# A graph-attention layer: W1's high part meets both halves of h2 in one 512-column matmul, and VectorE adds the halves

## What was changed

`fc1` multiplies W1's high part with h2's high and low parts side by side, in one matmul of 512 columns; the product of W1's low part still goes to the first 256 columns. VectorE adds the two halves of the bank into `m_in` with one `tensor_reduce`, gelu reads `m_in`, and the next `fc1` waits for that addition in place of gelu. For the blocks 8, 9 and 15 of a tile one more of the four sign chunks is made by ScalarE, one fewer by VectorE.

```diff
-        return range(1 if n == 0 or n == 1 and b < 3 or b in (3, 4, 5) else 2, 4)
+        return range(1 if n == 0 or n == 1 and b < 3 or b in (3, 4, 5, 8, 9, 15) else 2, 4)
...
+        m_in = sb("m_in", [P, 2, 256], F32)
...
-            def gelu(m, p, h, of=turn[:, 0, :]):
-
-                act.wait_ge(fc1_done, 16 * m + (8 * p + h + 1))
-                act.activation(m_f[:, h % 2, :], of[:, 0:256], ACT.Gelu, bias=c1[:, h:h + 1])
-                act.activation(m_h[:, h % 2, :], of[:, 0:256], ACT.Gelu, bias=c1[:, h:h + 1])\
+            def gelu(m, p, h):
+
+                act.wait_ge(fc1_added, 16 * m + (8 * p + h + 1))
+                act.activation(m_f[:, h % 2, :], m_in[:, h % 2, :], ACT.Gelu, bias=c1[:, h:h + 1])
+                act.activation(m_h[:, h % 2, :], m_in[:, h % 2, :], ACT.Gelu, bias=c1[:, h:h + 1])\
                    .then_inc(gelu_done, 1)
...
                 if not (m == 0 and p == 0 and h == 0):
-                    pe.wait_ge(gelu_done, 16 * m + (8 * p + h - free))
+                    pe.wait_ge(fc1_added, 16 * m + (8 * p + h - free))
                 for c in range(KC):
                     w, wl = w1h[:, c, P * h:P * h + P], w1l[:, c, P * h:P * h + P]
-                    pe.matmul(to[:, 0:256], w, h2h[:, p, c, :], start=(c == 0), stop=False)
-                    pe.matmul(to[:, 0:256], w, h2l[:, p, c, :], start=False, stop=False)
+                    pe.matmul(to.rearrange("p (v i) -> p v i", v=2), w, h2[:, :, p, c, :], start=(c == 0), stop=False)
                     mm = pe.matmul(to[:, 0:256], wl, h2h[:, p, c, :], start=False, stop=(c == KC - 1))
...
+            def add_fc1(m, p, h, of=turn[:, 0, :]):
+
+                nth = 16 * m + 8 * p + h
+                dve.wait_ge(fc1_done, nth + 1)
+                if nth > 1:
+                    dve.wait_ge(gelu_done, nth - 1)
+                dve.tensor_reduce(m_in[:, h % 2, :], of.rearrange("p (v i) -> p i v", v=2), AX_X, ALU.add)\
+                   .then_inc(fc1_added, 1)
...
+                def add_fc1_of(j):
+                    if j < 8 and halves > 1:
+                        add_fc1(n - 2, 1, j)
+                    if j >= 8 and halves > 0:
+                        add_fc1(n - 1, 0, j - 8)
+
+                if j:
+                    add_fc1_of(j - 1)
                 if j == 0 and halves > 1:
                     low_m(n - 2, 0, 7)
...
                 if j == 15:
+                    add_fc1_of(15)
                     sum_parts(n)
...
+                add_fc1(m - 1, 1, j, of=turn[:, j % 2, :])
                 low_m(m - 1, 1, j)
...
+                add_fc1(m, 0, j, of=turn[:, j % 2, :])
                 low_m(m, 0, j)
...
+                add_fc1(m, 1, j, of=turn[:, j % 2, :])
                 low_m(m, 1, j)
```

More of the change, by code:

```diff
@@ L304, in gat_layer @@
         fc1_done = sem("fc1_done")
+        fc1_added = sem("fc1_added")
         gelu_done = sem("gelu_done")
@@ L710, in _ @@
                     move_h2(m, 0, j - 6, of=acc[:, 2 + j % 2, :])
-                gelu(m - 1, 1, j, of=turn[:, j % 2, :])
+                gelu(m - 1, 1, j)
             for j in range(8):
@@ L714, in _ @@
                     move_h2(m, 1, j - 5, of=acc[:, 2 + j % 2, :])
-                gelu(m, 0, j, of=turn[:, j % 2, :])
+                gelu(m, 0, j)
             for j in range(8):
-                gelu(m, 1, j, of=turn[:, j % 2, :])
+                gelu(m, 1, j)
         @block.tensor
```

## The program it belongs to

```python
h   = layernorm(x, ln1_g, ln1_b)
Wh  = h @ W                                   # 8192 x 64
e   = leaky(f_src[:, None] + f_dst[None, :])  # slope 0.2
att = softmax(where(adj > 0, e, -9e15), axis=1)
x   = x + (att @ Wh) @ fc_w.T + fc_b
h2  = layernorm(x, ln2_g, ln2_b)
m   = gelu(h2 @ fc1_w.T + fc1_b, exact)       # 8192 x 1024
out = x + m @ fc2_w.T + fc2_b
```

## Where the time went without the edit

| what | value |
|---|---|
| time, median of 3 (lowest to highest) | 1682.09 us (1677.98 to 1683.96) |
| time of the profiled execution | 1674.35 us |
| its span in the profile | 1672.4 us |
| TensorE matmul busy | 1627.4 us (97%), granted clock 0.991 |
| VectorE busy | 1251.8 us (75%) |
| ScalarE busy | 1200.9 us (72%) |
| from 800 to 900 us: TensorE, VectorE, ScalarE busy | 100.00, 77.10, 74.47 us |
| from 1600 us to the end (72 us): the same | 63.06, 25.91, 19.17 us |

### Profiler output for the unedited kernel

One profiled execution on the slowest core, in us unless ns is written; L12 is line 12 of the kernel. 1 busy time (PEld: TensorE's weight loads), 2 busy tenths in 40 slices (PEclk: granted clock), 3 DMA queues, 4 the chain that ended last, 5 costly groups with the idle time before them and its releaser, 6 DMA issues.

```text
span 1672.4 us, 34521 instructions
## 1 busy us (share of the span) xinstructions
PE 1627.4 (97%) x14155; PEld 1501.3 (90%) x14155; DVE 1251.8 (75%) x2371; ACT 1200.9 (72%) x1534; POOL 73.8 (4%) x173
## 2 busy tenths in 40 slices
PE   9977899999999999999999999999999999999988
PEld 9967789999999999999999999999999999999977
DVE  6778788786787778786777778786777778786642
ACT  3879988777777777777777777777777777777322
POOL 2210000000000000000000000000000000000000
PEclk9998899999999999999999999999999999999999
DMA  9999998888888888989888889889889889887010
GB/s 233 242 248 266 230 256 209 196 199 215 206 209 204 204 203 211 199 197 213 207 206 206 202 200 213 200 197 212 207 206 205 205 197 215 201 196 188 27 38 26
DMA packets 173358, 330.23 MB, mean 197 GB/s; under 512 B 19088, under 2 KB 19344, under 8 KB 171152
## 3 DMA queue, kind: packets, MB, share of 16 engines
q1 hardware_dynamic: 104720, 202.14, 49.8%
q10 hardware_dynamic: 68352, 125.86, 33.8%
q0 software_dynamic: 128, 0.03, 0.0%
HBM read 311.14 MB, written 16.81 MB: 196 GB/s over the span
## 4 chain that ended last, share of the span: by engine, by line
PE 89%; DMA 3%; DVE 3%; ACT 2%; SPq 1%; issue 1%; ACTq 0%; POOL 0%; DVEq 0%; POOLq 0%
PE acc L805 19%; PE acc L807 19%; PE turn L849 7%; PE turn L851 7%; PE turn L850 7%; PE rowp L860 7%; PE rowp L861 7%; PE rowp L862 7%; DMA adj_ring<-in_adj 3%; PE rowp L744 2%; PE turn L838 2%; PE turn L726 1%; PE turn L828 1%; PE turn L829 1%; ACT byte_ring L606 1%
## 5 line engine op out<-in xcount | busy, mean ns | idle before, releaser
L805 PE MATMUL acc<-uv,edges 128*128 128x195 bf16 x4096 | 741.4, 251 | 20.9 <-DVE edges L1100 13.7
L807 PE MATMUL acc<-uv,signs 128*128 128x195 bf16 x4032 | 726.8, 250 | 0.0
L805 PEld LDWEIGHTS acc<-uv,edges 128*128 128x128 fp8e4 x4096 | 407.0, 99 | 82.6 <-issue 64.0
L606 ACT ACTIVATE byte_ring<-adj_ring 128x2048 int8<-128x2048 int32 x238 | 451.0, 1895 | 29.6 <-DVE edges L1071 21.6
L615 ACT ACTIVATE signs<-srows,sd_tab 128x512 int8<-128x512 f32 x552 | 434.7, 866 | 20.6 <-PE acc L807 20.6
L807 PEld LDWEIGHTS acc<-uv,signs 128*128 128x128 fp8e4 x4032 | 399.2, 99 | 1.0
L646 ACT ACTIVATE m_f<-turn,c 128x256 f32<-128x256 f32 x256 | 121.1, 473 | 361.3 <-PE turn L851 361.3
L849 PE MATMUL turn<-h,w1h 128*128 128x256 f32 x1024 | 302.7, 296 | 1.9 <-DVE h L1199 1.9
L851 PE MATMUL turn<-h,w1l 128*128 128x256 f32 x1024 | 289.2, 282 | 0.0
L850 PE MATMUL turn<-h,w1h 128*128 128x256 f32 x1024 | 288.7, 282 | 0.0
L1204 DVE TENSOR_TENSOR m_l<-m_f,m_h 128x256 fp32r<-128x256 f32 x256 | 107.6, 420 | 172.1 <-ACT m_h L647 172.1
(11 more groups left out here) (138 smaller groups left out, 1546.3 us busy)
## 6 DMA issues: line engine op xcount, KB each, us to landing
adj_ring<-in_adj SPq DMA_DIRECT2D x480, 256.0 KB, 4.2
adj_ring<-in_adj ACTq DMA_DIRECT2D x472, 256.0 KB, 5.3
xnext<-in_x SPq DMA_DIRECT2D x32, 512.0 KB, 7.1
out_rows<-xrows SPq DMA_DIRECT2D x32, 512.0 KB, 5.6
adj_ring<-in_x SPq DMA_DIRECT2D x28, 256.0 KB, 10.3
uv<-in_adj SPq DMA_DIRECT2D x24, 256.0 KB, 12.7
adj_more<-in_adj SPq DMA_DIRECT2D x24, 256.0 KB, 14.8
adj_last<-in_adj SPq DMA_DIRECT2D x24, 256.0 KB, 14.6
```

The lines of the kernel that those rows point to most:

```text
L606: act.activation(byte_ring[:, i % BYTES, :].bitcast(I8), adj_at(16 * n + i), ACT.Sign, scale=-1.0, bias=0.5)\
L805: pe.matmul(acc[:, s, 0:PART], eb[:, (b // 4) % 2, b % 4, P * s:P * s + P, k], uv[:, c, 0:PART], start=(c == 0), stop=(c == NT - 1), skip_ ...
L807: mm = pe.matmul(acc[:, s, PART:2 * PART], sign_bytes(16 * n + b, FP8)[:, P * s:P * s + P, k], uv[:, c, PART:2 * PART], start=False, stop= ...
```

## Measured

The kernel now needs 0.71% more time.

The changed kernel takes 1691.27 us (median of 7, 1687.95 to 1693.71) against 1679.96 us for the kernel before (median of 7): ratio 1.0071, 95% interval 1.0053 to 1.0089. It is 11 us slower.

A forecast was written before the change was run, and what follows sets the result against it. TensorE was taken to set the pace, with VectorE having slack in the steady tiles. The terms -8 + 6 + 6 + 2 = +6 us gave 1688 us, 8 times in 10 between 1675 and 1708.

The forecast's parts named there:

- the term for the end: Last 24 slots: addition in series before gelu, behind add_attention and normalise2 in VectorE's order; estimated 6 us lost.
- The matmul saving of 8 us: fc1 on TensorE: merging two 256-column matmuls into one of 512 saves 0.008 us, 1024 times, about 8 us.
- The stall of 0.4 us a tile: Border of two tiles: next fc1 waits for the addition after attention_rows; 0.4 us, 14 times, 6 us, much uncertainty.
- The 2 us in the first tile with a perceptron: First tile with a perceptron, where VectorE also splits the weights: estimated 2 us lost.

## Review

### Why the total came near and the term for the end did not

**The main cause.** The change is slower because of the slots behind the last attention, 24 of them, in which TensorE has no attention matmuls left to do while VectorE's addition lengthens its way to fc2. With the change in these slots alone the kernel was 0.63% slower than the one before (1689.68 us); with these slots and the one before them undone, and the change kept everywhere else, it was level (1675.95 us, ratio 0.9998). The stretch from the fc1 of the last attention slot to the end took 89.6 us before, 103.0 us with the change and 89.5 us with the end undone. It is the addition and not the wide matmul: with the addition alone this stretch took 102.6 us, with the wide matmul alone 88.9.

**How the chain grew.** Eight of these slots also carry, for the last tile, add_attention (the attention's output added to x, and the statistics of the second layernorm), normalise2 (scaling by them) or low_h2 (the low part of h2). In two of them VectorE's timeline of the kernel before reads (start us, duration us, engine, line, operation; in brackets the idle time and what ended it), with ScalarE's first gelu instruction:

```profile
1602.14 0.42 DVE L1204 TENSOR_TENSOR m_l<-m_f,m_h 128x256 fp32r<-128x256 f32 x1 [2.85 <-ACT m_h L647]
...
1605.04 0.55 DVE L1193 TENSOR_SCALAR work<-xrows,mv,rstd 128x512 f32<-128x512 f32 x1 [0.93 <-POOL rstd L500]
1606.31 0.42 DVE L1204 TENSOR_TENSOR m_l<-m_f,m_h 128x256 fp32r<-128x256 f32 x1 [0.72 <-ACT m_h L647]
...
1605.43 0.47 ACT L646 ACTIVATE m_f<-turn,c 128x256 f32<-128x256 f32 x1 [3.33 <-PE turn L851]
```

and of the changed kernel:

```profile
1614.44 0.43 DVE L1214 TENSOR_TENSOR m_l<-m_f,m_h 128x256 fp32r<-128x256 f32 x1 [0.97 <-ACT m_h L649]
...
1617.34 0.55 DVE L1194 TENSOR_SCALAR work<-xrows,mv,rstd 128x512 f32<-128x512 f32 x1 [0.94 <-POOL rstd L502]
1617.81 0.68 DVE L1209 TENSOR_REDUCE m_in<-turn 128x256 f32<-128x512 f32 x1
1619.46 0.42 DVE L1214 TENSOR_TENSOR m_l<-m_f,m_h 128x256 fp32r<-128x256 f32 x1 [0.97 <-ACT m_h L649]
...
1618.52 0.51 ACT L648 ACTIVATE m_f<-m_in,c 128x256 f32<-128x256 f32 x1 [4.12 <-DVE m_in L1209]
```

From low_m (the low part of gelu's result) to low_m it took 4.17 us before and 5.02 us after, 0.85 us more. Before, gelu started as soon as fc1 was done, 0.39 us after the start of normalise2's last instruction (L1193), and low_m came 1.27 us after that start. Now VectorE must add first, gelu starts only then, VectorE idles 0.97 us for it, and low_m comes 2.12 us after. The Trainium skill, TensorE: Matmul & The Clock Gate, section "Architectural detail: the array is 16× 32×32, not 1× 128×128", calls VectorE's queue a strict FIFO. The trace agrees: nothing of VectorE's later work runs in the 0.97 us. Of the 0.85 us the addition and the step to gelu are 0.71, gelu 0.06, and the place of the addition behind normalise2 at most the remaining 0.08. So in such a slot an earlier place had little to win. With the additions ahead of the statistics and of the other work the first wait for low_m fell from 4.4 to 3.3 us, but the end took 109.8 us (ratio 1.0142), because then the statistics waited up to 2.23 us for fc1.

**The step that was mis-sized: 6 us at the end.** The prediction put the addition in series before gelu, which is right, and priced the end at 6 us. It measured 13.4 us in the traces. By stretches of TensorE's timeline it is 5.6 us in the first slots, 3.3 us in each of the two rounds of add_attention and low_h2, and 1.2 us in the rest. Two things were missed. In the first slots the addition delays sum_parts (the sums of a tile's attention), attention_rows (the attention's output, made of them) stands ahead of the next addition, and fc2 waits 4.4 us for low_m instead of 1.5. In the six microseconds after that wait the granted clock is 0.50, and the matmuls of 512 columns start 0.43 us apart instead of 0.23, for another 2.5 us (one fc1 and one fc2 took 2.56 and 2.72 us against 1.40 and 1.39). With only the addition ahead of sum_parts left, the end was 92.7 us, 3.2 above the kernel without it. And the lengthened chain is paid in low_h2's slots too, not in the four of add_attention alone. In the slots with nothing but fc1 and fc2 the addition costs TensorE nothing: a pair takes 1.40 + 1.39 us in the changed trace and 1.43 + 1.39 in the one before.

**The matmul saving of 8 us was right.** The prediction took it from the distance between starts, not from durations. The wide matmul alone brought the period of a tile from 93.95 to 93.40 us: 0.55 us over 64 merged pairs, 8.5 ns each, and 0.56% of the time (0.9944). The durations, 296 and 282 ns for two narrow matmuls against 410 for the wide one, would have promised 168 ns a pair. The Trainium skill, TensorE: Matmul & The Clock Gate, section "Back-to-back issue gap", gives the gap of an isolated matmul at the full clock as proportional to the columns plus about 2.5 ns; by that alone, an estimate, a merged pair would save 2.5 ns. The direction agrees with the trace, the size does not: the measured 8.5 ns holds for these matmuls, each with a weight load, and a merged pair has one weight load fewer.

**The stall of 0.4 us a tile was right in size and place, not in the wait.** The prediction had the next fc1 wait for the addition that comes after attention_rows. The addition alone brought the tile from 93.95 to 94.39 us, 0.44 us, and the trace has all of it at the border of two tiles, in one slot: from the start of its fc1 to that of its fc2 it takes 1.78 us instead of 1.43, and its fc2 1.50 instead of 1.39. But there fc2 waits, for low_m, and no fc1 waits for an addition: low_m stands behind sum_parts, and sum_parts now behind an addition that waits 1.09 us for fc1. At the last border, with the addition ahead of sum_parts undone, the 1.78 us went back to 1.43. That the size was met is luck in part. Together with the saving the tile went from 93.95 to 93.88 us.

**The 2 us in the first tile with a perceptron were about right.** From its third fc1 to its seventh it took 26.7 to 27.7 us in the five traces with the addition there, and 24.2 to 24.3 us in the three without: a loss of 2.4 to 3.6 us, in slots in which VectorE, which also splits the weights there, has hardly a gap. The moved signs are in the same five traces, so they are not taken apart from the addition. The 4.6 us that the changed trace was late at its first fc1 need not be the change's: the same instant fell between 226.5 and 240.4 us in the eight traces, 240.4 in one whose program up to there is that of the kernel before.

**The sum.** With the saving of 8 us, 6 us at the tile borders, 2 us in the first tile and 13.4 us at the end the prediction would have said +13 us instead of +6; the medians differ by 11.3 us. The time, 1688 us against 1691.27, came nearer than the difference because the prediction started from the median of three, 1682.09 us, and the kernel before has a median of seven of 1679.96: that part is luck.

### What to carry to other kernels

A change that trades one engine's throughput for a longer chain between engines has to be judged stage by stage: where other work fills the gaps it pays only the throughput, and where TensorE waits for the end of the chain it pays the added latency each time. Look at the drain of a software pipeline first, and in it at the slots where the chain and the busiest engine wait for each other: here 5% of the time held 13.4 us of loss, more than the 11.3 us between the medians, while slots of the drain without such waits lost nothing. The old form could have been kept in these slots. Price a merged matmul by the distance between starts, never by the durations of pipelined instructions.

### What the runs showed of the hardware that was not expected

Merging two 256-column float32r matmuls into one of 512 with one weight load fewer saved 8.5 ns a pair. One wait of 4.4 us in a busy TensorE was followed by six microseconds at a granted clock of 0.50 (1.2 GHz); with the addition alone, after a wait of the same 4.4 us, the granted clock was 0.72 over six. Shorter waits were followed by a fall too: 0.66 over four microseconds after a wait of 2.7 us (the last 24 slots undone), 0.58 over four after one of 3.3 us (the change in these slots alone). With the last 24 slots and the addition ahead of sum_parts undone the longest wait was 1.5 us and the clock stayed at 1.00.
